# Three float32r passes for the first expert products of two full layers, lengths taken inside the normalisation, and a mean summed by chunk

**Profile.** How to read it: one execution, slowest core, us unless ns; L and a number is a source line. 1 busy time by engine, 2 the same in 40 slices (tenths; PEclk the granted TensorE clock), 3 DMA queues, 4 the chain that set the end, 5 groups by cost and what they waited for, 6 DMA issues and landing times.

```text
span 1486.9 us, 19160 instructions
## 1 busy us (share of the span) xinstructions
PE 1171.6 (79%) x5315; PEld 730.9 (49%) x5315; DVE 812.2 (55%) x1961; ACT 718.9 (48%) x1545; POOL 593.8 (40%) x605
## 2 busy tenths in 40 slices
PE   7466667664685998977589978699997886799993
PEld 3354555444554876743334445344442345576662
DVE  2797786768666322237567735355554337443333
ACT  4454433343355443437333466565657355455543
POOL 4777777777403777750000000000000000677773
PEclk9686767866587999989799999899999896799996
DMA  7678778769411111146576400110001102111115
GB/s 209 214 231 278 234 240 280 227 206 304 150 33 45 52 49 52 50 115 179 145 171 149 98 1 0 54 61 1 0 0 71 57 1 57 40 50 50 53 49 173
DMA packets 118067, 164.58 MB, mean 111 GB/s; under 512 B 23764, under 2 KB 81256, under 8 KB 117485
## 3 DMA queue, kind: packets, MB, share of 16 engines
q0 software_dynamic: 32128, 93.24, 20.2%
q1 hardware_dynamic: 85551, 69.60, 17.1%
q10 hardware_dynamic: 288, 0.52, 0.1%
HBM read 143.68 MB, written 20.54 MB: 110 GB/s over the span
## 4 chain that ended last, share of the span: by engine, by line
PE 51%; DVE 15%; POOL 12%; issue 9%; DMA 7%; ACT 6%; SPq 0%; POOLq 0%; DVEq 0%; ACTq 0%
POOL arena L2331 8%; PE bank L816 7%; PE bank L833 5%; DVE spare L2062 4%; PE bank L1098 4%; PE bank L1108 4%; PE bank L1103 4%; PE bank L609 4%; PE bank L604 3%; PE bank L824 3%; PE bank L226 3%; PE bank L237 2%; DMA y_rows<-scaled,sparse_index 2%; POOL arena L940 2%; PE bank L1512 2%
## 5 line engine op out<-in xcount | busy, mean ns | idle before, releaser
L2331 POOL DMA_INDIRECT arena<-quad_table,index x256 | 250.2, 977 | 89.7 <-issue 74.3
L2062 DVE SCALAR_TENSOR_TENSOR spare<-arena,corner,spare 128x128 f32<-128x128 f32 x768 | 225.9, 349 | 72.6 <-ACT spare L1616 65.6
L940 POOL DMA_INDIRECT arena<-x_rows,sparse_index x142 | 137.6, 969 | 226.0 <-DVE sparse_index L796 183.3
L816 PE MATMUL bank<-wbig,arena 128*128 x426 | 170.2, 509 | 0.0
L945 POOL DMA_INDIRECT y_rows<-scaled,sparse_index x142 | 143.3, 1009 | 48.1 <-issue 38.4
L1512 PE MATMUL bank<-hid,deform_w 128*128 128x128 f32 x558 | 116.3, 395 | 42.8 <-ACT hid L1626 42.8
L1512 PEld LDWEIGHTS bank<-hid,deform_w 128*128 128x128 f32 x558 | 108.8, 300 | 52.7 <-ACT hid L1626 52.7
L833 PE MATMUL bank<-wbig,hid 128*128 (+1 forms) x994 | 134.2, 275 | 0.0
L1616 ACT ACTIVATE spare<-arena,corner 128x128 f32<-128x128 f32 x256 | 85.2, 396 | 92.1 <-DMA arena<-quad_table,index 72.3
L1506 PE MATMUL bank<-ident,spare 128*128 128x128 f32 x279 | 57.6, 339 | 90.7 <-DVE spare L2062 90.7
L833 PEld LDWEIGHTS bank<-wbig,hid 128*128 128x128 f32 (+1 forms) x994 | 122.1, 192 | 0.2 <-issue 0.2
(11 more groups left out here) (329 smaller groups left out, 2226.5 us busy)
## 6 DMA issues: line engine op xcount, KB each, us to landing
arena<-gates_dram SPq DMA_DIRECT2D x5, 2048.0 KB, 14.3
arena<-gates_dram SPq DMA_DIRECT2D x5, 1280.0 KB, 13.3
wbig<-_L_conv_embedding_inputs SPq DMA_DIRECT2D x16, 392.0 KB, 6.1
quad_table<-rowmaj SPq DMA_DIRECT2D x16, 256.0 KB, 4.4
arena<-quad_table,index POOLq DMA_INDIRECT x256, 3.8
x_rows<-rowmaj SPq DMA_DIRECT2D x16, 256.0 KB, 2.4
xpad<-y_rows SPq DMA_DIRECT2D x16, 256.0 KB, 3.4
flat<-y_rows SPq DMA_DIRECT2D x16, 256.0 KB, 4.2
```

The source lines that it names most:

```text
L816: mm = nc.tensor.matmul(ps[1 + 2 * part + j % 2][:, 0:wide], t_.x[:, j % 2], wbig[:, at], start=True, stop=True)
L940: nc.gpsimd.indirect_dma_start(out=t_.xin[:, j % GATHER_RING], out_offset=None, in_=m.x_rows, in_offset=row).then_inc(t_.gathered[j % GATH ...
L2062: ins = nc.vector.scalar_tensor_tensor(dst, src, w, dst, ALU.mult, ALU.add)
L2331: nc.gpsimd.indirect_dma_start(out=quads(u, k), out_offset=None, in_=d.table[t // IT], in_offset=row).then_inc(d.gathered[u][k // 3], 16)
```

**Old kernel.**

| quantity | value |
|---|---|
| median of 3 runs (lowest to highest) | 1487.83 us (1483.11 to 1494.07) |
| the profiled execution | 1489.0 us, span 1486.9 us |
| PE busy | 1171.6 us (79%) |
| DVE busy | 812.2 us (55%) |
| ACT busy | 718.9 us (48%) |
| POOL busy | 593.8 us (40%) |
| chain that ended last | PE 51%, DVE 15%, POOL 12%, issue 9%, DMA 7%, ACT 6% |
| granted TensorE clock, 752 to 850 us (step 3) | 0.99 |
| granted TensorE clock, 960 to 1117 us (step 5) | 1.00 |

**Task.**

```python
def _layernorm(x, axis=-1, eps=1e-05):
    m = jnp.mean(x, axis=axis, keepdims=True)
    v = jnp.var(x, axis=axis, keepdims=True)
    return (x - m) / jnp.sqrt(v + eps)
...
# step 3: every token through each of 8 experts, weighted by gates (two of 8 non-zero)
h = jax.nn.gelu(tokens @ w1[e] + b1[e], approximate=False)
y = h @ w2[e] + b2[e]
out = out + combine[:, e:e + 1] * y
...
# step 5: 8 dense experts, three products each: W1, batch norm, relu, W2, batch norm, relu, Wo;
# the gates are a softmax over Wr applied to the mean of the four images
...
# step 6: unit vectors over the channels, then a 3x3 convolution to 32 clusters
def l2norm(x, axis):
    n = jnp.sqrt(jnp.sum(x * x, axis=axis, keepdims=True))
    return x / jnp.maximum(n, EPS)
```

**Change tried.** The first product of steps 3 and 5 was one f32 matmul. Now ScalarE copies the weights and each chunk into float32r (the rounded halves), VectorE subtracts them from the originals (the rests, also float32r), and TensorE adds three float32r matmuls in the same bank: high weights by high input, low weights by high input, high weights by low input. The weights and the first two chunks are rounded ahead of the loop, after the gates are copied out of PSUM; the other six chunks are rounded within it. The mean of images in step 5 is added chunk by chunk between the normalisation's multiplications. In step 6 the lengths are taken from the variance that the normalisation has in PSUM, one more logarithm, exponential and two VectorE operations per chunk, all in the normalisation's loop; the second pass with its squares and sums of squares is gone. The wait of the transposes on all eight unit chunks is new.

```diff
@@ -223,6 +223,8 @@
             x_ready(pe, s, i)
             if i >= 4:
                 pe.wait_ge(normed, ln_count[s] + CREDIT + i - 3)
+                if s == 6:
+                    pe.wait_ge(c6.unit, i - 3)
             nc.tensor.matmul(ps[i % 4][:], centre[:], chunk(xT, i), start=True, stop=True).then_inc(centred, 1)
         def variance_pe(pe, s, i):
@@ -234,6 +236,8 @@
             pe.wait_ge(squared, base + i + 1)
             if i >= 2:
                 pe.wait_ge(log_ready, base + i - 1)
+                if s == 6:
+                    pe.wait_ge(c6.len_in, i - 1)
             nc.tensor.matmul(ps[4 + i % 2][:], mean[:], squares[:, i % 2], start=True, stop=True).then_inc(var_ready, 1)
         def square_act(act, s, i):
@@ -253,9 +257,12 @@
             take_mean_off(pe, s, 0)
             take_mean_off(pe, s, 1)
             for i in range(NCH):
+                if s == 6:
+                    variance_pe(pe, s, i)
                 if i + 2 < NCH:
                     take_mean_off(pe, s, i + 2)
-                variance_pe(pe, s, i)
+                if s != 6:
+                    variance_pe(pe, s, i)
                 if s in layer and i >= 2:
                     logits_pe(pe, layer[s], i - 2)
             if s in layer:
...
+            m.w_first, m.w_rest = xpad_flat[:, 0:E * C], xpad_r[:].rearrange("p a b c -> p (a b c)")[:, 0:E * C]
+            m.w_high, m.w_low = quad9_r[:].rearrange("p u q -> p (u q)").rearrange("p (e h) -> p e h", e=E), m.w_rest.rearrange("p (e h) -> p e h", e=E)
...
@@ -490,6 +501,7 @@
             n = E * m.rows
             halves = 2 if n > 128 else 1
             nc.scalar.copy(gatesT[0:min(n, 128), 0:halves, :], ps[5][0:min(n, 128), 0:halves * TILE].rearrange("p (h t) -> p h t", h=halves)).then_inc(gatesT_sb, 1)
+            halves_act(act, m)
         def gates_dve(dve, m, step):
             nt = m.rows
@@ -595,13 +607,49 @@
                 sp.wait_ge(gate_scaled, m.q0 + CREDIT + (i - 1) * E)
                 gates_load(sp, m, i % 2, slice(i * CH, (i + 1) * CH))
+        def first_product(pe, m, q, bank):
+            i, e = q // E, q % E
+            if e == 0:
+                pe.wait_ge(*t_.x_rest.at(NCH * m.nd + i + 1))
+            high, low = m.w_high[:, e, :], m.w_low[:, e, :]
+            nc.tensor.matmul(bank, high, x_high(i), start=True, stop=False)
+            nc.tensor.matmul(bank, low, x_high(i), start=False, stop=False)
+            nc.tensor.matmul(bank, high, chunk(flat_r, i), start=False, stop=True).then_inc(hidden_ready, 1)
+        def x_high(i):
+            return hid_r[:, i % 2, 3]
+        def halves_act(act, m):
+            act.wait_ge(logits_ready, m.n + 1)
+            loaded(act, f"moe{m.s}")
+            nc.scalar.copy(quad9_r[:].rearrange("p u q -> p (u q)"), m.w_first).then_inc(t_.w_round.sem, 1)
+            x_high_act(act, m, 0)
+            x_high_act(act, m, 1)
+        def x_high_act(act, m, i):
+            if i >= 2:
+                act.wait_ge(hidden_ready, m.g0 + (i - 1) * E)
+            nc.scalar.copy(x_high(i), chunk(flat, i)).then_inc(t_.x_round.sem, 1)
+        def halves_dve(dve, m):
+            dve.wait_ge(*t_.w_round.at(m.nd + 1))
+            nc.vector.tensor_tensor(m.w_rest, m.w_first, quad9_r[:].rearrange("p u q -> p (u q)").bitcast(F32), ALU.subtract)
+            x_rest_dve(dve, m, 0)
+            x_rest_dve(dve, m, 1)
+        def x_rest_dve(dve, m, i):
+            dve.wait_ge(*t_.x_round.at(NCH * m.nd + i + 1))
+            nc.vector.tensor_tensor(chunk(flat_r, i), chunk(flat, i), x_high(i).bitcast(F32), ALU.subtract).then_inc(t_.x_rest.sem, 1)
         def experts_pe(pe, m):
             norm_done(pe, m.s)
             def hidden(q):
                 pe.wait_ge(hid_ready, m.g0 + q + 1)
-                nc.tensor.matmul(ps[q % BANKS][:], m.w1[:, q % E, :], chunk(flat, q // E), start=True, stop=True).then_inc(hidden_ready, 1)
+                first_product(pe, m, q, ps[q % BANKS][:])
             def result(q):
                 pe.wait_ge(gate_scaled, m.q0 + q + 1)
@@ -619,6 +667,8 @@
                 act.wait_ge(hidden_ready, m.g0 + q + 1)
                 act.wait_ge(gate_scaled, m.q0 + q + 1)
                 nc.scalar.activation(hid[:, q % 2, 0], ps[q % BANKS][:], ACT.Gelu, bias=m.b1[:, q % E, 0:1]).then_inc(hid_ready, 1)
+                if q % E == 2 and E < q < (NCH - 1) * E:
+                    x_high_act(act, m, q // E + 1)
         def scale_dve(dve, m, q):
@@ -643,10 +693,13 @@
             nc.vector.tensor_tensor(xi, xi, scaled[:, q % 2], ALU.add).then_inc(added[m.s], 1)
         def experts_dve(dve, m):
+            halves_dve(dve, m)
             for q in range(NCH * E):
                 scale_dve(dve, m, q)
                 if q:
                     add_dve(dve, m, q - 1)
+                if q % E == 4 and E < q < (NCH - 1) * E:
+                    x_rest_dve(dve, m, q // E + 1)
             add_dve(dve, m, NCH * E - 1)
@@ -1095,7 +1148,7 @@
             for q in range(NCH * E + 2):
                 if q < NCH * E:
                     pe.wait_ge(hid_ready, m.g0 + q + 1 + BANKS - CREDIT)
-                    nc.tensor.matmul(ps[q % 2][:], m.w[0][:, q % E, :], chunk(flat, q // E), start=True, stop=True).then_inc(hidden_ready, 1)
+                    first_product(pe, m, q, ps[q % 2][:])
                 if 1 <= q <= NCH * E:
                     r = q - 1
                     pe.wait_ge(hid_ready, m.g0 + r + 1 + BANKS)
@@ -1120,12 +1173,17 @@
                     act.wait_ge(m.hidden2, r + 1)
                     act.wait_ge(gate_scaled, m.q0 + r + 1)
                     nc.scalar.activation(hid[:, r % 2, 1], ps[2 + r % 2][:], ACT.Relu, bias=m.bn_bias[:, 1, e:e + 1], scale=m.bn_scale[:, 1, e:e + 1]).then_inc(m.act2, 1)
+                    if e == 2 and E < r < (NCH - 1) * E:
+                        x_high_act(act, m, r // E + 1)
         def dense_dve(dve, m):
+            halves_dve(dve, m)
             for q in range(NCH * E):
                 scale_dve(dve, m, q)
                 if q:
                     add_dve(dve, m, q - 1)
+                if q % E == 4 and E < q < (NCH - 1) * E:
+                    x_rest_dve(dve, m, q // E + 1)
             add_dve(dve, m, NCH * E - 1)
         def dense_setup_dve(dve, m, step):
@@ -1140,12 +1198,18 @@
             step(nc.vector.tensor_tensor(bi, bi, sc, ALU.mult))
             nc.vector.tensor_tensor(bi, bi, be_, ALU.add).then_inc(m.bn_ready, 1)
-        def dense_feat_dve(dve, m, step):
-            norm_done(dve, m.s)
-            img = [flat[:, b * PIX:(b + 1) * PIX] for b in range(B)]
-            step(nc.vector.tensor_tensor(m.feat, img[0], img[1], ALU.add))
-            step(nc.vector.tensor_tensor(m.feat, m.feat, img[2], ALU.add))
-            step(nc.vector.tensor_tensor(m.feat, m.feat, img[3], ALU.add))
+        def norm5_dve(dve, m, step):
+            def feat_add(i):
+                part = m.feat[:, (i % CPB) * CH:(i % CPB + 1) * CH]
+                norm_done(dve, 5, i)
+                step(nc.vector.tensor_tensor(part, chunk(flat, i - CPB) if i < 2 * CPB else part, chunk(flat, i), ALU.add))
+            for i in range(NCH):
+                norm_mult(dve, 5, i)
+                if i > CPB:
+                    feat_add(i - 1)
+            feat_add(NCH - 1)
             nc.vector.tensor_scalar(m.feat, m.feat, 1.0 / B, None, ALU.mult).then_inc(m.feat_ready, 1)
...
@@ -1835,15 +1900,57 @@
                 if 1 <= b <= B:
                     denominators(b - 1)
+        def norm6_act(act):
+            def length_log(i):
+                nr = silu[:, i % 2]
+                act.wait_ge(c6.len_in, i + 1)
+                nc.scalar.activation(nr, nr, ACT.Ln, scale=float(C) * RAISE).then_inc(c6.len_log, 1)
+            def length_exp(i):
+                nr = silu[:, i % 2]
+                act.wait_ge(c6.len_log, i + 1)
+                nc.scalar.activation(nr, nr, ACT.Exp, scale=-0.5, bias=c6.raised[:, 0:1]).then_inc(c6.len_ready, 1)
+            nc.scalar.preload_act_table_set(LN_EXP)
+            act.wait_ge(c6.ones, 1)
+            square_act(act, 6, 0)
+            square_act(act, 6, 1)
+            for i in range(NCH):
+                log_act(act, 6, i)
+                if i + 2 < NCH:
+                    square_act(act, 6, i + 2)
+                length_log(i)
+                exp_act(act, 6, i)
+                length_exp(i)
+        def norm6_dve(dve):
+            loaded(dve, "vlad")
+            for i in range(NCH):
+                nc.vector.memset(c6.rows[i][:, :, C:C + 1], 1.0)
+            nc.vector.memset(c6.raised[:], 0.5 * float(np.log(RAISE))).then_inc(c6.ones, 1)
+            def longer(i):
+                dve.wait_ge(log_ready, ln_count[6] + i + 1)
+                if i >= 2:
+                    dve.wait_ge(c6.unit, i - 1)
+                nc.vector.tensor_scalar(silu[:, i % 2], ps[4 + i % 2][:], 1e-24 * 1e-6 / C, None, ALU.max).then_inc(c6.len_in, 1)
+            for i in range(NCH):
+                if i:
```

(67 more changed lines are left out.)

**Predicted.** TensorE was taken to bound the dense layer, VectorE with its loop through ScalarE the other. Dense -12, other layer -6, rounding +4, mean -4, lengths -4 sum to -22, so 1466 us; range 1451 to 1482 us.

**After the run.** The edit saved 1.5% of the run time.

The kernel after took 1465.35 us (median of 4 runs, 1462.81 to 1467.34) beside 1487.82 us before; the ratio is 0.9852 with an interval of 0.9825 to 0.988. The profiled execution took 1467.34 us, its span 1465.5 us.

The account below looks back on a forecast made before the run.

Parts of the forecast that it names:

- The price of a pass: First products, both layers: a float32r pass goes at bfloat16 pace, 0.22 to 0.23 us, three taking 0.65 to 0.68 for 0.86.
- the rival: Both layers: a float32r pass takes 0.43 us, each step 0.43 us longer, about +52 us, 1536 us; slower given 0.09.
- The dense loop: Dense layer, 64 steps, TensorE never idle: three passes replace one f32 product, gaining 64 x 0.19 = 12 us.
- The loop of step 3: Layer of line 604: VectorE and its loop through ScalarE limit the step; 7 of 8 chunks gain, 56 x 0.12 = 6 us.
- The rounding: Ahead of the dense loop, copy, subtractions and handovers are on the path: +4 us; in the other layer hidden behind gates.
- The mean by chunk: Mean of images, 945.47 to 949.94 us before: nearly all goes under the normalisation, -4 us.
- The lengths: Lengths, 1141.84 to 1161.06 us before: squares and a product go, ScalarE's other functions stay, transposes wait for last chunk: -4 us.

**Why the prediction was right, and which of its steps missed.**

The main cause of the 22 us is that three float32r passes for a first product are cheaper than one f32 product: with the passes alone the kernel took 1477.86 us beside 1490.9 us, 12.1 us less, and with the mean and the lengths alone 1480.47 us, 8.8 us less. The two add up to 20.9 us of the 22.0. Their intervals, 7.9 to 16.2 and 6.3 to 11.5 us, overlap, but the profiles before and after the whole change say the same: -13.0 us in the stages where the passes and their rounding lie, -7.8 us in those of the mean and the lengths.

- **The price of a pass.** The forecast had no row of a float32r product. It assumed the pace of a bfloat16 product, 0.22 to 0.23 us, and named 0.43 us as the rival. The assumption came out: the dense loop shows 0.68 us for three passes, 0.23 each. The bfloat16 record of 390 ns that it started from is one of two; the other lasted 610 ns, at a granted clock of 0.50 where the first had 1.00. At 1.00 the trace before the change has two bfloat16 products starting 0.23 us apart (442.44 and 442.67 us). The Trainium skill, "FP8 and Floating Point Precision", section "TensorE Precision Notes", says that true FP32 goes through the array in four passes and that a reduced mode reads four-byte values at the array's native precision. The trace comes near the four: 0.86 / 0.23 is 3.7.
- **The dense loop.** Forecast 64 x 0.19 = 12 us, measured 160.18 - 149.50 = 10.7 us between VectorE's first and last scaling in it. TensorE still sets the step: it was busy for 150.6 of the 151 us from 949 to 1100 us, and leaving out one of the three passes, the low weights by the high input, took another 12.2 us from the loop. The term was a little too large because it used the middle of the range for the pass; a step fell from 2.57 to 2.40 us, which is 0.17.
- **The loop of step 3.** Forecast 6 us (its 56 x 0.12 is 6.7), measured 122.14 - 115.87 = 6.3 us from the gates to the last scaling and 93.7 - 87.6 = 6.1 us from the second chunk on, which are the chunks that it counted. One of its reasons missed. It said, without a row, that VectorE's round through ScalarE leaves little less than 1.6 us a step. When gates are there, most scalings follow at 1.45 to 1.55 us. The mean from the second chunk on is (846.11 - 758.52) / 55 = 1.59 us for other reasons. One is the added subtraction, behind which one step in each of six chunks takes 1.87 us. Another is the gates' DMA: waits of 0.9, 0.6 and 1.9 us, where the kernel before had none once the second chunk had begun. A chunk's gates are asked for when the chunk two ahead of it is scaled, and the faster loop comes back before the 2 MB, which take 14 us, have landed. The waits come at every second chunk, whose gates are one transfer; the gates of the others come in three parts and kept nobody waiting. The forecast only counted the wait at the beginning. So that the sum came out is in part luck. With one of the three passes left out this loop gained only 0.45 us.
- **The rounding.** Forecast +4 us ahead of the dense loop and nothing in step 3. Measured 11.46 - 7.49 = +4.0 us between the gates and the first scaling of the dense layer. In step 3 the first scaling came 2.1 us later after the gates than before, but the second chunk, which waits for its gates, started 28.3 us after them in place of 28.5: hidden, as forecast.
- **The mean by chunk.** Forecast -4 us, measured 28.54 - 24.37 = -4.2 us from the beginning of step 5 to its gates, the same in all three kernels that have it.
- **The lengths.** Forecast -4 us in one sum, measured -8.5 us up to the last unit chunk and +4.9 us behind it (+4.1 us in the kernel with mean and lengths alone), so -3.6. The forecast named both halves without sizing them, so the good sum is partly luck. The normalisation's loop is now one round of 3.09 us a chunk, through ScalarE's logarithms and exponentials with a VectorE operation between them, and the second pass over all chunks is saved. The 32 transposes, which began 3.1 us before the end of that pass, now stand between the last unit chunk and the convolution: that is 3.3 of the 4.9 us. The other 1.5 us are the transposes themselves, 6.5 us in place of 5.0, at a granted clock that stayed at 0.50 for longer (0.61 in their last 3 us where it was 0.98 before). No run takes the new wait of the transposes out again, so what it costs beyond these rows is not shown.

**What to carry to other kernels.**

Where TensorE sets the step, price each product by the distance of starts in a steady step, not by the record: three float32r passes cost 0.68 us where one f32 product of 512 columns cost 0.86, and a step of the dense layer fell from 2.57 to 2.40 us. Where another engine is only a little behind, the gain ends at that engine or at a DMA that is timed to the old step: in step 3 leaving out one of the three passes brought 0.45 us, against 12.2 us in the dense layer, and prefetched gates became the next wait. When two loops are merged, look at what ran beside the second one: here 4.1 to 4.9 of the 8.5 us that the merge saved were given back by transposes that lost their cover and ran for longer at a granted clock of 0.50.

**What was not expected of the hardware.**

The record of the first pass behind an f32 product is about twice as long as that of the others, 0.79 beside 0.39 us, though the three passes together cost 0.68: its start lies 0.46 us after the start of the f32 product ahead, which takes 0.86. A sum of records would have put three passes at 0.79 + 0.39 + 0.39 = 1.57 us.

The first passes of the dense layer went at half the pace, starting 0.42 to 0.43 us apart:

```profile
949.95 0.63 PE L616 MATMUL bank<-hid_r,spare_r 128*128 128x512 f32 x1
950.37 0.63 PE L617 MATMUL bank<-flat_r,quad_r 128*128 128x512 f32 x1
950.80 0.63 PE L615 MATMUL bank<-hid_r,quad_r 128*128 128x512 f32 x1
```

The granted clock was 0.50 from 949.3 to 954 us and 1.00 from 955 us to the end of the loop. The 3.25 us in which TensorE waited for the rounding did not bring it down: it was 1.00 from 931 to 936 us, 0.69 from 936 to 940 us, when TensorE ran no product, and 0.50 from 940 us on. The kernel before began its dense layer at 0.50 too (955.6 to 957 us). The Trainium skill, "TensorE: Matmul & The Clock Gate", section "What's actually happening", gives the two rates as 1.2 and 2.4 GHz. The granted clocks of 0.50 and 1.00 agree; the ratio of the paces, 0.43 to 0.23 us, is 1.9.
